# Packed words and scales ahead of the first FFN's kernel, and the sum of A through a column of ones

**Profile.** The page is one execution under the profiler, slowest core; times in us unless marked ns, Lnnn a source line. Parts: engine busy times, 40 slices in busy tenths (PEclk is TensorE's granted clock), DMA queues, the critical chain, the costliest instruction groups (busy, mean ns, idle before and its releaser), DMA issues.

```text
span 52.0 us, 996 instructions; the slowest of 8 cores (50.1 to 52.0 us)
## 1 busy us (share of the span) xinstructions
PE 45.5 (88%) x378; PEld 33.4 (64%) x378; DVE 28.3 (54%) x70; ACT 24.5 (47%) x54; POOL 23.0 (44%) x31
## 2 busy tenths in 40 slices
PE   4997996999999999999999954999799989999700
PEld 2334354397798986699976914893378579689500
DVE  2403999999020008442748407996447580799730
ACT  1907399857970762044091594363365935140000
POOL 5801809995036009990009999279500000482000
PEclk9999999999999999999999999999999999999999
DMA  0299899999999899995100000000000000000032
GB/s 0 50 320 196 272 306 148 239 384 257 249 317 315 258 314 367 319 372 249 63 13 0 0 0 0 0 6 0 13 0 0 0 6 0 13 0 0 0 103 98
DMA packets 2965, 6.82 MB, mean 131 GB/s; under 512 B 816, under 2 KB 1392, under 8 KB 2704
## 3 DMA queue, kind: packets, MB, share of 16 engines
q1 hardware_dynamic: 2672, 6.36, 41.2%
q10 hardware_dynamic: 288, 0.39, 2.4%
HBM read 6.49 MB, written 0.26 MB: 130 GB/s over the span
## 4 chain that ended last, share of the span: by engine, by line
DMA 31%; SPq 19%; PE 15%; POOL 14%; DVE 9%; ACT 4%; issue 3%; POOLq 0%; DVEq 0%
DMA q_scale<-in_q_scale 31%; POOL w_lo L896 7%; POOL w L902 5%; PE banks L643 5%; SPq L264 4%; PE banks L612 3%; DVE w L737 3%; SPq L271 3%; PE banks L620 3%; ACT prob L378 2%; PE banks L580 2%; POOL rstd L849 2%; DVE x L840 2%; SPq L268 2%; SPq L266 1%
## 5 line engine op out<-in xcount | busy, mean ns | idle before, releaser
L461 PEld LDWEIGHTS banks<-v,prob 128*128 128x128 f32 x64 | 7.7, 191 | 0.7 <-issue 0.4
L461 PE MATMUL banks<-v,prob 128*128 128x65 f32 x64 | 7.9, 274 | 0.0
L406 PE MATMUL banks<-const-bfloat16-1.0 128*128 128x512 bf16 (+1 forms) x16 | 5.9, 481 | 0.8 <-PEq L981 0.8
L896 POOL TENSOR_TENSOR w_lo<-w,w_hi 128x512 fp32r<-128x512 f32 x4 | 5.0, 1265 | 1.3 <-ACT w_hi L351 1.3
L324 ACT ACTIVATE prob<-banks 128x512 f32<-128x512 f32 (+1 forms) x6 | 4.2, 739 | 2.8 <-PE banks L446 2.7
L915 POOL TENSOR_TENSOR y<-x,bias_g 128x256 f32<-128x256 f32 x2 | 1.4, 729 | 7.8 <-DVE x L808 7.8
L689 DVE TENSOR_REDUCE neg_max<-banks 128x2 f32<-128x1024 f32 x4 | 4.6, 1213 | 0.0
L902 POOL TENSOR_TENSOR w<-q_f,q_scale 128x512 f32<-128x512 f32 x2 | 2.5, 1266 | 4.0 <-DMA q_scale<-in_q_scale 4.0
L406 PEld LDWEIGHTS banks<-const-bfloat16-1.0 128*128 128x128 bf16 x16 | 1.8, 124 | 3.6 <-issue 3.6
L529 PE MATMUL banks<-kern,x1t 128*128 128x256 f32 x16 | 4.2, 392 | 0.0
L351 ACT ACTIVATE w_hi<-w 128x512 fp32r<-128x512 f32 x4 | 2.5, 632 | 3.3 <-POOL w L902 1.7
(11 more groups left out here) (135 smaller groups left out, 97.7 us busy)
## 6 DMA issues: line engine op xcount, KB each, us to landing
lora_ab<-in_lora_ab SPq DMA_DIRECT2D x4, 512.0 KB, 8.3
kern<-in_kern SPq DMA_DIRECT2D x1, 1024.0 KB, 13.8
q_scale<-in_q_scale SPq DMA_DIRECT2D x1, 1024.0 KB, 16.2
bias_rows<-in_bias_rows SPq DMA_DIRECT2D x1, 512.0 KB, 15.0
pack_c<-in_pack_c SPq DMA_DIRECT2D x1, 321.0 KB, 15.1
ctx<-in_ctx ACTq DMA_DIRECT2D x1, 256.0 KB, 3.4
x_in<-in_x SPq DMA_DIRECT2D x1, 256.0 KB, 3.7
xt_in<-in_xt SPq DMA_DIRECT2D x1, 256.0 KB, 10.1
```

What stands on the lines that cost most here:

```text
L406: mm(bank[b][:, 0:width], idle_stationary, idle_moving[:, 0:width], start=True, stop=True)
L461: last = mm(bank[b][:, k * V1C:k * V1C + V1C], prob[:, b, c, cols(k)], v0[:, c, b, :], start=(c == 0 and k == 0), stop=(c == KC - 1 and k ...
L896: g.tensor_tensor(w1_lo[:, k, :], w1[:, k, :], w1_hi[:, k, :].bitcast(F32), ALU.subtract).then_inc(w1_lo_done, 1)
```

**Old kernel.**

| | before |
|---|---|
| median of 3 runs | 53.7 us (53.69, 53.7, 55.49) |
| the profiled execution: its own time | 53.91 us |
| its span on the profiled core (core 5); on all cores | 52.0 us; 50.1 to 52.0 us |
| busy share of TensorE / VectorE / ScalarE / GpSimd | 88% / 54% / 47% / 44% |
| chain that ended last: DMA of q_scale | 31% of the span |
| chain: SyncE issuing transfers / PE / POOL / DVE | 19% / 15% / 14% / 9% |
| granted TensorE clock, slowest core and the others | 1.000; 0.998 to 1.000 |

**Reference program.**

```python
x = x + tanh(g_xattn[0]) * L0_xattn(layernorm(x), ctx)
x = x + tanh(g_ffn[0])   * L0_ffn(layernorm(x))    # x @ kernel + bias + LoRA (gated A, B and shared A, B)
x = x + tanh(g_xattn[1]) * L1_xattn(layernorm(x), ctx, ctx)   # 8 heads
x = x + tanh(g_ffn[1])   * L1_ffn(layernorm(x))    # x @ dequantised int8 weights + bias
```

**Patch.** SyncE issues `q_words` and `q_scale` ahead of `kern`; `pack_c` becomes the last input transfer. GpSimd dequantises its two chunks ahead of the kernel's sum, and `inverse_root(1)` stands ahead of all four splits. VectorE dequantises chunk 0 ahead of its wait for `pack_c`. The sum of A is no longer a matmul group and a copy of its own: `x1t` has a 129th column of ones, so that the product with A also gives the sums, as column 128 of `zt`. TensorE computes `zt` ahead of the parts of `u0`, and more of the kernel's products ahead of the low-rank ones. ScalarE makes three of the four high parts ahead of `bias_g` and `zt`.

```diff
-        x1t = sb("x1t", [P, KC, P])
+        x1t_one = sb("x1t", [P, KC, P + 1])
+        x1t = x1t_one[:, :, 0:P]
...
-        zt = sb("zt", [LROWS + 1, P])
+        zt = sb("zt", [LROWS + 1, P + 1])
...
@@ SyncE
             sp.dma_start(xt_in[:], a["xt"]).then_inc(xt_inn, 16)
+            sp.dma_start(q_words[:], a["q_words"]).then_inc(q_in, 16)
+            sp.dma_start(q_scale[:], a["q_scale"]).then_inc(scale_in, 16)
             sp.dma_start(kern[:], a["kern"]).then_inc(kern_in, 16)
             sp.dma_start(a_t[:, :, SHARED], a["share_a"]).then_inc(share_a_in, 16)
             sp.dma_start(b_stack[SHARED, :], a["share_b"]).then_inc(share_b_in, 16)
-            sp.dma_start(q_words[:], a["q_words"]).then_inc(q_in, 16)
             sp.dma_start(bias_rows[:], a["bias_rows"]).then_inc(rows_in, 16)
             sp.dma_start(pack_c[:], a["pack_c"]).then_inc(pack_c_in, 16)
-            sp.dma_start(q_scale[:], a["q_scale"]).then_inc(scale_in, 16)
@@ ScalarE
-            act.wait_ge(a_sum_ready, 1)
-            A(a_sum[:], bank[5][0:LROWS, 0:1], ACT.Copy).then_inc(a_sum_done, 1)
+            weight_high(W_ORDER[0])
+            weight_high(W_ORDER[1])
+            weight_high(W_ORDER[2])
 
             act.wait_ge(rows_in, 16)
             for i, g in enumerate((GF0, GF1)):
                 A(bias_g[:, i, :], bias_rows[:, i, :], ACT.Copy, scale=tg[:, g:g + 1]).then_inc(bias_done, 1)
...
-            weight_high(W_ORDER[0])
-            weight_high(W_ORDER[1])
             act.wait_ge(z_ready, 1)
-            A(zt[:], bank[2][0:LROWS + 1, 0:P], ACT.Copy).then_inc(z_done, 1)
+            A(zt[:], bank[2][0:LROWS + 1, 0:P + 1], ACT.Copy).then_inc(z_done, 1)
...
-            weight_high(W_ORDER[2])
             weight_high(W_ORDER[3])
@@ TensorE
-            pe.wait_ge(share_a_in, 16)
-            pe.wait_ge(a_done, 1)
-            for k in range(KC):
-                last = mm(bank[5][0:LROWS, 0:1], a_t[:, k, 0:LROWS], ones[:, 0:1], start=(k == 0), stop=(k == KC - 1))
-            last.then_inc(a_sum_ready, 1)
-            pe.wait_ge(kern_added, 3)
-            for k in range(KC):
-                mm(bank[6][R * k:R * k + 1, 0:P], ones[:, 0:1], kern_sum[:, cols(k)], start=True, stop=False)
...
             last.then_inc(x1_ready, 1)
+            pe.wait_ge(share_a_in, 16)
+            pe.wait_ge(a_done, 1)
             for k in range(KC):
-                last = mm(bank[2][0:LROWS + 1, 0:P], a_t[:, k, :], x1t[:, k, :], start=(k == 0), stop=(k == KC - 1))
+                last = mm(bank[2][0:LROWS + 1, 0:P + 1], a_t[:, k, :], x1t_one[:, k, :], start=(k == 0), stop=(k == KC - 1))
             last.then_inc(z_ready, 1)
-            pe.wait_ge(a_sum_done, 1)
+            for k in range(1, KC):
+                under_kernel(0, k)
+            pe.wait_ge(kern_added, 3)
+            for k in range(KC):
+                mm(bank[6][R * k:R * k + 1, 0:P], ones[:, 0:1], kern_sum[:, cols(k)], start=True, stop=False)
+            pe.wait_ge(z_done, 1)
             pe.wait_ge(b_done, 2)
             pe.wait_ge(share_b_in, 16)
             for k in range(KC):
-                last = mm(bank[6][R * k:R * k + 1, 0:P], a_sum[:], b_stack[0:LROWS, cols(k)], start=False, stop=True)
+                last = mm(bank[6][R * k:R * k + 1, 0:P], zt[0:LROWS, P:P + 1], b_stack[0:LROWS, cols(k)], start=False, stop=True)
             last.then_inc(u0_ready, 1)
-            for k in range(1, KC):
-                under_kernel(0, k)
-            under_kernel(1, 0)
-            pe.wait_ge(z_done, 1)
+            for k in range(KC - 1):
+                under_kernel(1, k)
             pe.wait_ge(u0_done, KC)
             under_lora(0)
-            for k in range(1, KC):
-                under_kernel(1, k)
+            under_kernel(1, KC - 1)
             under_lora(1)
@@ VectorE
...
+            dve.wait_ge(q_in, 16)
+            dve.wait_ge(scale_in, 16)
+            dequantise(0)
             dve.wait_ge(pack_c_in, 16)
             v.tensor_scalar(wo1_g[:], wo1_t, tg[:, GX1:GX1 + 1], None, ALU.mult).then_inc(wo1_done, 1)
...
-            dve.wait_ge(q_in, 16)
-            dve.wait_ge(scale_in, 16)
-            dequantise(0)
             dequantise(3)
@@ GpSimd
+            g.memset(x1t_one[:, :, P:P + 1], 1.0)
...
+            dequantise(1)
+            dequantise(2)
             pool.wait_ge(kern_in, 16)
             for i in range(2):
                 g.tensor_tensor(kern_half[:, i, :], kern[:, 2 * i, :], kern[:, 2 * i + 1, :], ALU.add).then_inc(kern_added, 1)
             pool.wait_ge(kern_added, 2)
             g.tensor_tensor(kern_sum[:], kern_half[:, 0, :], kern_half[:, 1, :], ALU.add).then_inc(kern_added, 1)
...
-            dequantise(1)
-            dequantise(2)
+            inverse_root(1)
             weight_low(0)
-            inverse_root(1)
             weight_low(1)
             weight_low(2)
             weight_low(3)
```

More of the change, by code:

```diff
@@ L149, in flamingo_pair @@
         xbt = sb("xbt", [P, KC, P])
-        x1t = sb("x1t", [P, KC, P])
+        x1t_one = sb("x1t", [P, KC, P + 1])
+        x1t = x1t_one[:, :, 0:P]
         gate_select = sb("gate_select", [P, LORA_PARTS, R])
         a_rows = sb("a_rows", [LROWS, T // 2])
-        a_sum = sb("a_sum", [LROWS, 1])
         kern_half = sb("kern_half", [P, 2, T])
         kern_sum = sb("kern_sum", [P, T])
-        zt = sb("zt", [LROWS + 1, P])
+        zt = sb("zt", [LROWS + 1, P + 1])
         y0 = sb("y0", [P, T])
@@ L217, in flamingo_pair @@
         a_ready, a_done, u0_done = sem("a_ready"), sem("a_done"), sem("u0_done")
-        a_sum_ready, a_sum_done, kern_added = sem("a_sum_ready"), sem("a_sum_done"), sem("kern_added")
+        kern_added = sem("kern_added")
         u0_ready, z_ready, z_done = sem("u0_ready"), sem("z_ready"), sem("z_done")
@@ L339, in _ @@
                 A(q_f32[:, k - 1, :], q8[:, k, :], ACT.Copy).then_inc(q_f32_done, 1)
-            act.wait_ge(a_sum_ready, 1)
-            A(a_sum[:], bank[5][0:LROWS, 0:1], ACT.Copy).then_inc(a_sum_done, 1)
-            act.wait_ge(rows_in, 16)
-            for i, g in enumerate((GF0, GF1)):
-                A(bias_g[:, i, :], bias_rows[:, i, :], ACT.Copy, scale=tg[:, g:g + 1]).then_inc(bias_done, 1)
             def weight_high(k):
@@ L354, in _ @@
             weight_high(W_ORDER[1])
+            weight_high(W_ORDER[2])
+            act.wait_ge(rows_in, 16)
+            for i, g in enumerate((GF0, GF1)):
+                A(bias_g[:, i, :], bias_rows[:, i, :], ACT.Copy, scale=tg[:, g:g + 1]).then_inc(bias_done, 1)
             act.wait_ge(z_ready, 1)
-            A(zt[:], bank[2][0:LROWS + 1, 0:P], ACT.Copy).then_inc(z_done, 1)
+            A(zt[:], bank[2][0:LROWS + 1, 0:P + 1], ACT.Copy).then_inc(z_done, 1)
             act.wait_ge(u0_ready, 1)
@@ L531, in under_lora @@
             def under_lora(h):
-                mm(f0_part[h], zt[:], b_stack[:, FFN_PART[h]], start=False, stop=True).then_inc(f0_ready, 1)
+                mm(f0_part[h], zt[:, 0:P], b_stack[:, FFN_PART[h]], start=False, stop=True).then_inc(f0_ready, 1)
             pe.wait_ge(kern_in, 16)
@@ L718, in _, with dequantise @@
                 add_attention(0, k)
+            def dequantise(k):
+                v.tensor_tensor(w1[:, k, :], q8[:, k, :], q_scale[:, k, :], ALU.mult).then_inc(w1_dve_done, 1)
             dve.wait_ge(mix_ready, 1)
@@ L733, in _ @@
                 add_attention(1, k)
-            def dequantise(k):
-                v.tensor_tensor(w1[:, k, :], q8[:, k, :], q_scale[:, k, :], ALU.mult).then_inc(w1_dve_done, 1)
             dve.wait_ge(x1_ready, 1)
@@ L885, in _ @@
             g.tensor_tensor(xbt[:], xt_in[:], bv0_g[:].unsqueeze(1).broadcast_to([P, KC, P]), ALU.add).then_inc(xbt_done, 1)
[L887 to L891, removed]
             def weight_low(n):
@@ L905, in _ @@
             dequantise(2)
+            pool.wait_ge(kern_in, 16)
+            for i in range(2):
+                g.tensor_tensor(kern_half[:, i, :], kern[:, 2 * i, :], kern[:, 2 * i + 1, :], ALU.add).then_inc(kern_added, 1)
+            pool.wait_ge(kern_added, 2)
+            g.tensor_tensor(kern_sum[:], kern_half[:, 0, :], kern_half[:, 1, :], ALU.add).then_inc(kern_added, 1)
+            inverse_root(1)
             weight_low(0)
-            inverse_root(1)
             weight_low(1)
```

**Estimate beforehand.** The prediction took the waits through q_scale, the last transfer, and GpSimd's work behind it as the bound; pack_c takes back what q_scale gives, the second root at 36.9 to 37.0 against 37.1 us: about 0.1 us gain, 53.6 us, range 52.3 to 55.1.

**After the run.** The kernel now needs 6.0% more time.

The changed kernel takes 57.28 us (median of 4 runs, 57.08 to 57.69; two more took 56.77 and 57.28) against 53.87 us before: 1.060 times as long, 95% interval 1.045 to 1.074, or 3.4 us more.

The account below looks back on a forecast made before the run.

Parts of the forecast that it names:

- pack_c lands at about 27.2 us as the last transfer: Input queue: same bytes, so it ends at about 27.2 us as before, now with pack_c last, before at 24.75 us.
- x1t ends at 28.8 us, 2.2 us later: VectorE after pack_c at 27.2 us: 0.5 us small work, 1.05 us reciprocal and additions; x1t ended at 26.6 us before.
- on TensorE the shorter path of u0 offsets the later x1t: TensorE, x1t to last lora product: that product placed at 34.3 us, against 34.36 us before.
- The splits of the second weight on GpSimd set the second inverse root at 37.0 us: GpSimd behind the first root (near 31.4 us): four 1.25 us splits, 0.52 us next root; 36.9 to 37.0 against 37.1 us.
- The rival: TensorE's clock falls in about 2.6 us idle before x1t: some 2 us more matmul time, 55.7 us; slower by over 2%: 0.23.
- The central 53.6 us: Whole kernel: predicted time, with a gain of about 0.1 us; within 2% of the kernel before: chance 0.50.
- the case that the delay vanishes: Input queue: pack_c lands near 25.5 us instead, most of the delay vanishes, time near 52.2 us; faster by over 2%: 0.27.

**Why the prediction missed.**

**What costs the time.** The change makes pack_c the last transfer, VectorE waits for it in order ahead of x1t, TensorE stands idle for 1.2 to 3.4 us, and on seven of the eight cores of the profiled execution its clock falls to half for the work that follows. With matmuls of constants in that hole, and x1t just as late, the changed kernel kept its clock (0.99 or more on every core) and took 54.63 us instead of 57.28: 2.65 of the 3.4 us are the clock. With nothing but pack_c moved behind q_scale, the kernel before took 57.05 us: that one swap is enough. With VectorE's work on pack_c moved behind x1t, and pack_c still the last transfer, the changed kernel took 53.85 us: the loss is gone.

- **pack_c lands at about 27.2 us as the last transfer: right in kind, 0.8 us too late.** VectorE's first instruction on it began at 26.45 us on the profiled core and at 25.8 to 26.5 us on all eight; on that same core it was 24.35 us before. **x1t ends at 28.8 us, 2.2 us later: measured 28.89 us**, by luck, since two errors cancel. pack_c came earlier, and the third of VectorE's three small operations on it took 1.17 instead of 0.22 us while GpSimd was adding.
- **The step that failed: "on TensorE the shorter path of u0 offsets the later x1t", with the last lora product at 34.3 us.** It came at 38.21 us. The sum left the matmuls at full clock, although the prediction had itself worked out an idle stretch of 2.6 us ahead of them (measured: 2.58 us). Behind that stretch the clock stood at half, and from the first product to the last lora product the same matmuls took 9.74 us on the profiled core, against 6.77 us on the one core that kept its clock. That this core ended them at 33.72 us does not bear the step out, as its x1t was 1.5 us earlier than on the profiled core.
- **The splits of the second weight on GpSimd set the second inverse root at 37.0 us: did not come to matter.** The four splits did move behind the first root, but the second root began only at 39.79 us, released by the variance, which waited for the lora products. GpSimd, 14% of the chain before, is not on it any more.
- **The rival was the outcome.** The prediction named the falling clock as the way to lose, with about 2 us and 55.7 us; the size of the fall was 2.65 us. It was held back with the remark that the clock line showed no fall so far, which was one execution of a kernel that gave TensorE work in that place. A fresh idle stretch that the forecast itself brings in is not covered by that line. The chance of 0.23 for a slower kernel was too low, and the range ended at 55.1 us, below the price of a rival that the text had worked out.
- **The delay at full clock was under-priced too.** The central 53.6 us was for a kernel without the fall, and with the hole filled by matmuls of constants, where no core fell, it took 54.63 us. The mis-sized term is the path from the end of x1t to the last lora product: 5.5 us forecast (28.8 to 34.3), 6.34 us measured there (29.52 to 35.86).
- **What the earlier scales give is small and not settled.** With VectorE's work on pack_c behind x1t, the kernel took 1.001 times the time of before (0.997 to 1.005), and not the 52.2 us that the prediction named for the case that the delay vanishes. TensorE still stood idle for 0.69 us ahead of its first product with x1t, and in 9 of 10 executions single cores fell to a mean clock of 0.967 or less. With three matmuls of constants in that gap no core fell, and the ratio was 0.976 (0.964 to 0.989); but it rests on two of four executions (52.07 and 52.46 us), while the other two took 53.30 and 53.36 us, like the kernel before. The column of ones and the new order of zt and u0, put alone on the kernel before, measured 1.000 (0.996 to 1.004).

**What to carry to other kernels.**

When one transfer is moved ahead, look at the one that becomes last, and at what stands behind its wait in the in-order list of the engine that waits: three small operations whose results nobody read for another 9 us or more held up x1t here (done at 26.39 us and first read at 35.56 us on the core that kept its clock). When a forecast makes TensorE idle where it was busy, price the matmuls behind the gap at the durations of half clock as a case of its own, and look at all cores, since the slowest of eight sets the time. Work that is removed from TensorE can leave a gap, and the clock that is lost behind it can eat what the removal saves: the sum of A and the kernel's part of u0 had been filling one, 0.69 us long without them, and with this work taken out of the kernel before, and nothing moved among the transfers, it took 1.000 times as long.

**What the hardware showed that I had not expected.**

The length of the idle stretch alone does not decide whether the clock falls. In the profiled execution of the changed kernel the cores compare as follows (wait ahead of the first product, mean clock):

| core | 0 | 1 | 2 | 3 | 4 | 5 | 6 | 7 |
|---|---|---|---|---|---|---|---|---|
| wait, us | 1.57 | 2.58 | 2.63 | 2.21 | 1.63 | 2.28 | 3.37 | 1.16 |
| clock | 0.932 | 0.935 | 0.931 | 0.931 | 0.968 | 0.968 | 0.968 | 1.000 |

The longest wait cost less clock than the one of 1.57 us. With constants ahead of it a remaining wait of 2.05 us cost almost nothing (0.997), while in the kernel with pack_c's work moved behind x1t 0.69 us was enough on core 0 and not on the others. What else decides it, no run here shows.

A small VectorE operation can take several times as long while GpSimd works on SBUF: the scaling of bq (128x128, f32) took 0.22 us before, with GpSimd idle, and 1.17 us in the changed kernel, inside GpSimd's sum of the kernel (26.49 to 27.82 us); on the profiled core it added about 1 us to the hole. The Trainium skill, page "SBUF — State Buffer", section "SBUF: two separate sides", says that VectorE and GpSimd share one pair of ports as an exclusive lock, where the VectorE instruction is in a two-port mode or has two inputs in SBUF; the one that starts first has it for the whole instruction, and the other is blocked. In which mode this operation ran no trace here shows; its timing agrees with a lock, as the operation's end (27.91 us) follows the end of the sum by 0.09 us.

Not every core met this. On cores 0, 3, 4 and 7 the same operation began with the sum and took 0.21 us, as on core 0:

```profile
26.19 1.35 POOL L898 TENSOR_TENSOR kern_sum<-kern_half 128x512 f32<-128x512 f32 x1
26.21 0.21 DVE L730 TENSOR_SCALAR bq_s<-pack_c 128x128 f32<-128x128 f32 x1
```

Cores 1, 2, 5 and 6 lost about 1 us to it (on core 2 the first of the three operations, 1.34 us), and their waits are the four longest of the table. Cores 0, 3 and 4 lost their clock without it, behind waits of 1.57 to 2.21 us: there the late transfer alone was enough.
